# Softmax probabilities with the ten offsets innermost, in a fused attention and FFN block

### What does this kernel compute?

```python
# mask: token i sees i and i - 1, i - 2, i - 4, ..., i - 256
qkv = layernorm(x) @ W_qkv + b_qkv                    # 16 heads of 8
attn = softmax(where(mask, q @ k.T * 8 ** -0.5, -inf))
x = x + layernorm((attn @ v) @ W_proj + b_proj)
n = layernorm(x); n_prev = n shifted by one token (zeros first)
r = sigmoid((mu_r * n + (1 - mu_r) * n_prev) @ W_r.T)
k = (mu_k * n + (1 - mu_k) * n_prev) @ W_k.T
return x + layernorm(r * (square(relu(k)) @ W_v.T))
```

### Which lines change?

`prob` goes from (offset, token) to (token, offset): the ten offsets of a token are neighbours. Subtraction, exponential, sum and multiplication go through it in that order, and the transposes read one offset of 128 tokens with a step of ten elements (40 bytes). Beside that the slots of the first pair and of the last two are written out, one semaphore per batch of the pair takes the place of a shared one for `qk_ready`, `pv_dve` and `pv_pool`, several functions wait each time and no longer only at their first call, and the numbers of filler matmuls (`keep_clock`) at the beginning and the end differ.

```diff
-        prob = sb("prob", [P, NO, P + PAD])
+        prob = sb("prob", [P, P + PAD, NO])
@@ GpSimd
-                nc.gpsimd.tensor_tensor(prob[:, :, HALVES[h]], prob[:, :, HALVES[h]],
-                                        inv[:, HALVES[h]].unsqueeze(1).broadcast_to([P, NO, P // 2]), ALU.mult)\
+                nc.gpsimd.tensor_tensor(prob[:, HALVES[h], :], prob[:, HALVES[h], :],
+                                        inv[:, HALVES[h]].unsqueeze(2).broadcast_to([P, P // 2, NO]), ALU.mult)\
                   .then_inc(prob_ready, 1)
...
-                if n == 0:
-                    pool.wait_ge(probT_ready, nth(pair, s))
-                value_single(nc.gpsimd, par, s, PV_POOL[n][0]).then_inc(pv_pool, 1)
+                pool.wait_ge(probT_ready, nth(pair, s))
+                value_single(nc.gpsimd, par, s, PV_POOL[n]).then_inc(pv_pool[s], 1)
@@ VectorE
-                nc.vector.tensor_tensor(prob[:, :, HALVES[h]], sc_ps[:, 0:NO, HALVES[h]],
-                                        mx[:, HALVES[h]].unsqueeze(1).broadcast_to([P, NO, P // 2]), ALU.subtract)\
+                nc.vector.tensor_tensor(prob[:, HALVES[h], :], sc_ps[:, 0:NO, HALVES[h]].rearrange("p o t -> p t o"),
+                                        mx[:, HALVES[h]].unsqueeze(2).broadcast_to([P, P // 2, NO]), ALU.subtract)\
                   .then_inc(shifted, 1)
...
-                nc.vector.tensor_reduce(total[:, HALVES[h]], prob[:, :, HALVES[h]].rearrange("p o t -> p t o"), AX.X, ALU.add)\
+                nc.vector.tensor_reduce(total[:, HALVES[h]], prob[:, HALVES[h], :], AX.X, ALU.add)\
                   .then_inc(sum_ready, 1)
@@ ScalarE
-                nc.scalar.activation(prob[:, :, HALVES[h]], prob[:, :, HALVES[h]], ACT.Exp, scale=SCALE).then_inc(exp_ready, 1)
+                nc.scalar.activation(prob[:, HALVES[h], :], prob[:, HALVES[h], :], ACT.Exp, scale=SCALE).then_inc(exp_ready, 1)
@@ TensorE
-                    last = nc.tensor.transpose(sc_ps[:, w, :], prob[:, n, a:a + P], ident)
-                last.then_inc(probT_ps, 1)
+                    done = nc.tensor.transpose(sc_ps[:, w, :], prob[:, a:a + P, n], ident)
+                done.then_inc(probT_ps, 1)
```

More of the change, by code:

```diff
@@ L161, in attention_ffn_block @@
         k_ps, k_ready, q_done, v_ps, v_ready = sem("k_ps"), sem("k_ready"), sem("q_done"), sem("v_ps"), sem("v_ready")
-        qk_ready = sem("qk_ready")
+        qk_ready = [sem(f"qk_ready{s}") for s in range(2)]
         scores_ready = sem("scores_ready")
@@ L167, in attention_ffn_block @@
         probT_ready = sem("probT_ready")
-        pv_dve, pv_pool = sem("pv_dve"), sem("pv_pool")
+        pv_dve, pv_pool = [sem(f"pv_dve{s}") for s in range(2)], [sem(f"pv_pool{s}") for s in range(2)]
         att_ps, att_ready, y_ps = sem("att_ps"), sem("att_ready"), sem("y_ps")
@@ L192, in pairs, with count @@
             return q * 2 + (par + 1)
-        def moved(pair):
+        def count(pair, each, rank):
             q, par = pair
-            return len(PV_MOVED) if isinstance(q, int) and 2 * q + par == PAIRS - 1 else 0
+            return (2 * q + par) * each + rank
         def halves(pair, h):
@@ L204, in attention_ffn_block, with schedule @@
         first = (0, 0)
-        def schedule(engine, begin, slot):
+        second, seventh, eighth = (0, 1), (PAIRS // 2 - 1, 0), (PAIRS // 2 - 1, 1)
+        def schedule(engine, begin, slot, end):
             begin()
@@ L211, in schedule @@
                 slot((q, 1), (q, 0), (q - 1, 1))
-            last = PAIRS // 2 - 1
-            slot(None, (last, 1), (last, 0))
-            slot(None, None, (last, 1))
+            end()
         def pos(j):
@@ L356, in begin @@
                   .then_inc(first_coef, 1)
-                slot((0, 1), first, None)
+                normalize_probabilities(first, 0)
+                normalize_probabilities(first, 1)
+                coef1(second)
+                value_products(first, 0, 0)
+                value_products(first, 0, 1)
+                value_products(first, 0, 2)
+                value_products(first, 0, 3)
+                value_products(first, 0, 4)
+                value_products(first, 0, 5)
+                value_products(first, 1, 0)
+                value_products(first, 1, 1)
+                value_products(first, 1, 2)
+                value_products(first, 1, 3)
+                value_products(first, 1, 4)
+                coef3(first, 0)
+                value_products(first, 1, 5)
+                residual1(first, 0)
+                coef2(first, 0)
+                coef3(first, 1)
+                residual1(first, 1)
             def coef2(pair, s):
@@ new lines, in slot @@
+                value_products(b, 0, 1)
+                value_products(b, 0, 2)
+                value_products(b, 0, 3)
+                value_products(b, 0, 4)
+                coef4(c, 0)
+                value_products(b, 0, 5)
+                value_products(b, 1, 0)
+                value_products(b, 1, 1)
+                value_products(b, 1, 2)
+                value_products(b, 1, 3)
+                coef4(c, 1)
+                value_products(b, 1, 4)
+                coef3(b, 0)
+                value_products(b, 1, 5)
@@ new lines, in slot, with end @@
+                residual1(b, 0)
+                residual2(c, 0)
+                coef2(b, 0)
+                coef3(b, 1)
+                residual2(c, 1)
+                residual1(b, 1)
+            def end():
+                coef2(seventh, 1)
+                normalize_probabilities(eighth, 0)
+                normalize_probabilities(eighth, 1)
+                value_products(eighth, 0, 0)
+                value_products(eighth, 0, 1)
+                value_products(eighth, 0, 2)
+                coef4(seventh, 0)
+                value_products(eighth, 1, 0)
+                value_products(eighth, 1, 1)
+                value_products(eighth, 1, 2)
+                coef4(seventh, 1)
+                coef3(eighth, 0)
+                residual1(eighth, 0)
+                residual2(seventh, 0)
+                coef2(eighth, 0)
+                coef3(eighth, 1)
+                residual2(seventh, 1)
+                residual1(eighth, 1)
+                coef2(eighth, 1)
+                coef4(eighth, 0)
+                coef4(eighth, 1)
+                residual2(eighth, 0)
+                residual2(eighth, 1)
@@ L453, in _ @@
+            schedule(pool, begin, slot, end)
         @block.vector
@@ L544, in score_products @@
                             ALU.add, ALU.mult)
-                last.then_inc(qk_ready, 1)
+                last.then_inc(qk_ready[s], 1)
             def subtract_max(pair, h):
-                if h == 0:
-                    dve.wait_ge(scores_ready, pairs(pair))
+                dve.wait_ge(scores_ready, pairs(pair))
                 nc.vector.tensor_reduce(mx[:, HALVES[h]], sc_ps[:, 0:NO, HALVES[h]].rearrange("p o t -> p t o"), AX.X, ALU.max)\
@@ L566, in value_products, with value_products_moved @@
                 q, par = pair
-                if n == 0 and s == 0:
-                    dve.wait_ge(probT_ps, pairs(pair))
+                dve.wait_ge(probT_ps, pairs(pair))
                 for m in PV_DVE[n]:
[L570 to L575, removed]
+                    done = value_direct(par, s, m)
+                done.then_inc(pv_dve[s], 1)
+            def value_products_moved(s, n):
+                dve.wait_ge(probT_ready, nth(eighth, s))
+                value_single(nc.vector, 1, s, PV_POOL[n]).then_inc(pv_dve[s], 1)
             def mix(pair, s):
@@ L630, in slot @@
[L630 to L637, removed]
+                value_products(c, 1, 1)
+                score_products(b, 0, 0)
+                score_products(b, 0, 1)
+                score_products(b, 0, 2)
+                statistics_x(f, 0)
+                score_products(b, 1, 0)
+                score_products(b, 1, 1)
@@ new lines, in slot @@
+                score_products(b, 1, 2)
+                subtract_max(b, 0)
+                mix(c, 0)
+                subtract_max(b, 1)
+                invert_sum(b, 0)
+                invert_sum(b, 1)
+                statistics_x(f, 1)
+                gate(c, 0)
+                mix(c, 1)
+                value_products(b, 0, 0)
+                statistics_u(c, 0)
+                value_products(b, 0, 1)
+                value_products(b, 1, 0)
+                gate(c, 1)
+                statistics_u(c, 1)
@@ new lines, in end @@
+            def end():
+                value_products(seventh, 1, 1)
+                score_products(eighth, 0, 0)
+                score_products(eighth, 0, 1)
+                score_products(eighth, 0, 2)
+                score_products(eighth, 1, 0)
+                score_products(eighth, 1, 1)
+                score_products(eighth, 1, 2)
+                subtract_max(eighth, 0)
+                mix(seventh, 0)
+                subtract_max(eighth, 1)
+                invert_sum(eighth, 0)
```

(289 more changed lines are left out.)

293 lines of the change are left out of this document (45 added, 248 removed).

### Where does the old version spend its time?

One profiled execution on the slowest core, in us unless ns is written; L12 is line 12 of the kernel. 1 busy time (PEld: TensorE's weight loads), 2 busy tenths in 40 slices (PEclk: granted clock), 3 DMA queues, 4 the chain that ended last, 5 costly groups with the idle time before them and its releaser, 6 DMA issues.

```text
span 333.7 us, 6625 instructions
## 1 busy us (share of the span) xinstructions
PE 287.3 (86%) x2181; PEld 219.0 (66%) x2181; DVE 269.1 (81%) x693; ACT 242.6 (73%) x686; POOL 247.1 (74%) x347
## 2 busy tenths in 40 slices
PE   6899799799987999789978998799978997897750
PEld 6547777398745885578637874588457864797640
DVE  5898968889889898989889888989798978791141
ACT  1312357977898689976897789869997689658961
POOL 6100994589986998599868998699859986696514
PEclk9999999989999999999999999999999999999995
DMA  7110003000310011100310031001010011000101
GB/s 173 79 65 0 2 0 130 0 1 2 128 48 18 0 63 63 63 0 0 126 63 0 0 126 55 8 0 63 0 63 0 1 65 63 3 0 3 63 0 63
DMA packets 7217, 13.33 MB, mean 40 GB/s; under 512 B 1312, under 2 KB 2080, under 8 KB 7200
## 3 DMA queue, kind: packets, MB, share of 16 engines
q1 hardware_dynamic: 5216, 8.85, 7.6%
q10 hardware_dynamic: 1984, 4.26, 3.6%
HBM read 4.72 MB, written 4.19 MB: 27 GB/s over the span
## 4 chain that ended last, share of the span: by engine, by line
POOL 52%; ACT 17%; PE 11%; DVE 11%; issue 6%; DMA 1%; POOLq 1%; DVEq 0%; ACTq 0%
POOL pv L238 27%; POOL ln_rstd L327 8%; ACT xn L748 5%; POOL prob L384 5%; ACT xn L659 4%; POOL x L401 3%; DVE total L560 2%; PE sc_ps L870 2%; ACT yn L662 2%; ACT yn L739 2%; POOL ln_rstd L370 2%; PE at_ps L894 2%; DVE qk L542 2%; DVE xk L583 2%; POOL ln_rstd L362 2%
## 5 line engine op out<-in xcount | busy, mean ns | idle before, releaser
L542 DVE SCALAR_TENSOR_TENSOR qk<-q_ps,b_col,k_sb 128x512 f32<-128x512 f32 (+2 forms) x192 | 102.2, 608 | 12.2 <-PE q_ps L857 12.2
L238 POOL TENSOR_TENSOR pv<-probT,v_sb 128x512 f32<-128x512 f32 (+2 forms) x118 | 98.5, 870 | 2.3 <-ACT probT L699 2.3
L894 PEld LDWEIGHTS at_ps<-ident,pv 128*128 128x128 f32 x640 | 72.4, 141 | 18.3 <-issue 9.0
L894 PE MATMUL at_ps<-ident,pv 128*128 128x128 f32 x640 | 80.7, 273 | 1.7 <-POOL pv L238 1.7
L384 POOL TENSOR_TENSOR prob<-prob,inv 128x640 f32<-128x640 f32 x16 | 24.7, 1545 | 30.5 <-DVE inv L563 30.2
L229 DVE TENSOR_TENSOR pv<-sc_ps,v_sb 128x512 f32<-128x512 f32 x64 | 40.0, 677 | 2.1 <-PE sc_ps L879 1.7
L870 PE MATMUL sc_ps<-qk,head_sum 128*32 128x512 f32 (+1 forms) x384 | 38.4, 526 | 1.1 <-DVE qk L542 1.1
L362 POOL TENSOR_TENSOR ln_rstd<-ln_var,minus_half 128x4 f32<-128x4 f32 x16 | 16.3, 1018 | 22.5 <-ACT xn L748 22.5
L659 ACT ACTIVATE un<-u,ln_shift,ln_rstd 128x128 f32<-128x128 f32 x64 | 26.4, 485 | 8.8 <-POOL ln_shift L378 8.8
L916 PE MATMUL xk_ps<-wr_cur,xe 128*128 128x128 f32 x128 | 26.4, 290 | 4.7 <-ACT v_sb L689 3.9
L327 POOL TENSOR_TENSOR ln_rstd<-ln_veps,minus_half 128x4 f32<-128x4 f32 (+1 forms) x23 | 28.4, 1233 | 1.8
(11 more groups left out here) (103 smaller groups left out, 605.8 us busy)
## 6 DMA issues: line engine op xcount, KB each, us to landing
x_sb<-in_L_attn_x SPq DMA_DIRECT2D x16, 256.0 KB, 2.8
x_res<-x_sb ACTq DMA_DIRECT2D x8, 512.0 KB, 2.9
out<-o_sb SPq DMA_DIRECT2D x7, 512.0 KB, 2.8
out<-o_sb SPq DMA_DIRECT2D x2, 256.0 KB, 2.0
w_qkv<-in_L_attn_W_qkv SPq DMA_DIRECT2D x1, 192.0 KB, 3.9
w_proj<-in_L_attn_W_proj SPq DMA_DIRECT2D x1, 64.0 KB, 3.9
bp_all<-in_L_attn_b_proj ACTq DMA_DIRECT2D x1, 64.0 KB, 5.3
w_ffn<-in_L_ffn_W_r SPq DMA_DIRECT2D x1, 64.0 KB, 4.7
```

Source lines behind the costliest of these rows:

```text
L238: last = eng.tensor_tensor(pv[s][:, n, js:js + blocks, :].rearrange("p j (h d) -> p (j h) d", d=DH), probT[s][:, w, jt * H:(jt + blocks) * ...
L542: last = nc.vector.scalar_tensor_tensor(qk[s][:, n, jt, pt], q_ps[:, jt, pt], b_col[:, 0:1], k_sb[s][:, js, ps], ALU.add, ALU.mult)
L894: last = nc.tensor.matmul(at_ps[s][:, jt, :], pv[s][:, m, js, :], ident2[:, P - a:2 * P - a], start=start and m == groups[n][0] and jt == ...
```

### How fast was the old version?

| | |
|---|---|
| median of 3 runs | 335.4 us (335.36 to 336.44) |
| profiled execution | 335.49 us, span 333.7 us |
| PE busy | 287.3 us (86%) |
| DVE busy | 269.1 us (81%) |
| ACT busy | 242.6 us (73%) |
| POOL busy | 247.1 us (74%) |
| chain that ended last | POOL 52%, ACT 17%, PE 11%, DVE 11%, issue 6% |

### What was expected?

One softmax per pair of batches was taken to bound the kernel. Value products 0.5 us earlier over eight pairs gave 4 us, less 1 us for extra waits: 332.5 us predicted, range 327 to 342.

### What happened to the run time?

Change in run time: -2.5%.

| | before | after |
|---|---|---|
| median | 335.41 us (335.36 to 336.44) | 326.98 us (326.76 to 328.64) |
| ratio | | 0.9749, 95% interval 0.9717 to 0.9782 |
| profiled execution: time, span | 335.49, 333.7 us | 328.64, 326.9 us |
| PE, DVE, ACT, POOL busy | 287.3, 269.1, 242.6, 247.1 us | 292.6, 263.7, 242.7, 241.3 us |

The kernel is 2.5% faster, 8.4 us. The profiled execution of the changed kernel is one of its longer ones; its tail is taken up further down.

What follows compares the result with a forecast made beforehand.

Steps and rivals of the forecast that it cites:

- The size of the two operations: VectorE's sum falls from 1229 ns to about 818, 0.41 us twice; GpSimd's multiplication from 1545 to at most 1350, 0.2 twice.
- The subtraction: VectorE's difference in the softmax keeps its 824 ns, since the maximum already reads PSUM with that stride.
- What the coefficients wait for: Layer norm coefficients on GpSimd, before the value products: inputs measured by VectorE behind the last reciprocal; 0.8 us earlier.
- The strided weight load: TensorE's transposes load elements 40 bytes apart: each load 82 ns longer, the twelve 1.0 us longer per pair.
- my sum: Per pair: coefficients 0.8 us earlier, ScalarE's copy about 0.8 + 0.2 - 1.0, so nothing; value products start 0.5 us earlier.
- The copy's error: ScalarE's copy, ready near 181.67 before the change, was to come about 0.8 + 0.2 - 1.0 us earlier, so nothing.
- my coefficients: GpSimd's layer norm coefficients, ending near 182.19 before the change, were to come 0.8 us earlier.
- a stride that costs nothing: Exception for the transposes' weight loads: with a free stride the coefficients bound and the time is near 328 us.
- the extra waits: Waits written into every engine's program, some with a register's value: 1 us off the total gain.

### Why was the prediction wrong?

I had predicted 332.5 us, 3 us faster; measured were 327.0, 8.4 us faster. The direction was right and the size was not.

**Main cause.** The time comes from the new order of `prob` alone. With only that the kernel took 327.0 us; with everything else of the change and the old order 335.1, against 335.3. In each pair of batches the way from the softmax's first sum to GpSimd's first value product became 1.20 us shorter (7.83 to 6.63), and the pairs follow each other by that much sooner, 34.9 us instead of 36.1. Of the 1.20, 0.89 is VectorE's two sums over neighbours (1229 to 785 ns each), 0.26 GpSimd's second multiplication (1545 to 1289 ns), and the rest is small change of the layer norm coefficients behind. GpSimd's first multiplication runs beside the second sum; had it stayed as long as it was, it would have held the second one up, so its saving is needed and adds nothing of its own.

Eight times 1.20 would be 9.6 us. In the profiled execution of the kernel with the new order alone two slots lost 0.6 and 0.7 of it (35.53 and 35.62 us instead of 34.9), where TensorE's granted clock fell to 0.50 shortly before the transposes; that leaves 8.3, about what this kernel gained.

**The size of the two operations: right.** I took 818 ns for the sum, from the maximum over as many elements; it took 785. I took at most 1350 ns for the multiplication, from the value products that also repeat one operand innermost; it took 1289. The subtraction should stay and did (824, 825).

**What the coefficients wait for: wrong, the multiplication left out.** Before its value products GpSimd works out coefficients of the next pair's layer norm. I let these come 0.8 us earlier, by both sums, through the statistics that VectorE takes behind the second reciprocal, and gave the multiplication no part in it. Both sums do count, with 0.89. But it is the second multiplication that carries this on, and not the statistics: GpSimd runs in order and has both multiplications ahead of the coefficients. In the kernel before the statistics were ready at 179.00, and the second multiplication ended at 179.45. It starts less than 0.1 us behind the second reciprocal in both kernels, and its own saving of 0.26 comes on top. So the coefficients start 1.15 us earlier, counted from the start of the first sum, and end 1.20 earlier. The statistics came 0.89 us earlier (4.65 us behind the start of the first sum, then 3.76) and are still ready first, by little.

Shortening one thing at a time bears this out. The first sum alone gave 3.5 us, the second alone 1.8, both multiplications alone 2.0. The second sum gives less alone because the full-length first multiplication then ends last, and shorter multiplications alone give only the second's saving, because the first's turns into a longer wait (0.12 to 0.38 us) for the second reciprocal. Together these are 7.3 us, and the new order gave 8.3: with both shortened, the second sum counts in full.

**The strided weight load: wrong, more than four times too dear.** The value products also wait for ScalarE's copy of the transposed probabilities. I gave the twelve weight loads of the transposes 1.0 us more, by what the strided sum paid for each element over the maximum. Each load grew by about that much (141 to 208 ns, where I had 82 more), but they overlap each other, and the twelve took 1.51 us instead of 1.29: 0.22 us, not twelve times 67 ns. With that the copy is ready at 176.09, 0.29 us ahead of the end of the coefficients, and where the granted clock stays up the stride costs nothing: with packed loads in place of the strided ones the pairs still follow each other by 34.95 us. The forecast read the time of one instruction as if it were the pace of a row of them. The trace of the kernel before said it already: twelve loads of 141 ns in 1.29 us, 108 ns apart.

So both things that the products wait for were put too late. Counted from the start of the first sum, the coefficients came 1.2 us earlier where I had 0.8, and the copy 0.98 (7.32 us before, 6.34 after) where I had nothing. The products start when the later of the two is there, which made my sum 0.5 us a pair. The copy's error hides the other: with the right copy and my coefficients it would have been 0.8, and the missing multiplication is most of the last 0.4.

For a stride that costs nothing I had named 328 us, and had it as the exception. That figure doesn't follow from my own terms: eight times 0.8 us gives 329.0, and with 1 us for the extra waits 330.0. That it lies close to the 327.0 measured is luck.

**The extra waits: charged 1 us, cost none that shows.** With the old order and all of the rest the kernel took 335.1 us, ratio 0.9993 (0.9983 to 1.0003).

The Trainium skill, SBUF — State Buffer, section Door 1: The DMA port swizzle, says that each access that goes on to another 16-byte line of SBUF pays a penalty. The trace agrees for VectorE (a sum with a step of 768 bytes 1229 ns, over neighbours 785) and for one weight load (208 ns at 40 bytes, 141 packed), and shows that for the row of loads little of it is left.

### What carries over to other kernels?

When an engine does an operation and then the next thing in its order, ask whether that next thing waits for its data or for the engine: here the end of the statistics (179.00) and of the multiplication (179.45) stood in the timeline of the kernel before. Savings in two operations that feed each other in halves do not add up one by one: what a shorter sum gives depends on whether the multiplication of the first half is done when the second reciprocal comes. A chain of waits follows one way back, and a second one that ends at almost the same time is not in it, so look at both in the timeline. And cost a change of an operand's stride by the time of the whole row of instructions, start to end, not by the duration of one.

### What did the runs show of the hardware?

A strided read does not cost every engine the same. VectorE's sum from SBUF took 1229 ns with a step of 768 bytes and 785 over neighbours, while its difference from PSUM took 824 ns in rows and 825 with a step of 512 bytes. GpSimd's product of 640 elements took 1545 ns with a second operand that changes with each element and 1289 with one that stays for ten; the order of its other operand and of its output changed as well, and no run separates these.

VectorE and GpSimd hold each other up in the tail, in the last pair, where VectorE does value products that GpSimd does elsewhere. The groups of these products with 256 elements on VectorE, in the kernel before and then in the changed one:

```profile
L238 DVE TENSOR_TENSOR pv<-probT,v_sb 128x256 f32<-128x256 f32 x4 | 1.5, 412 | 0.0
```

```profile
L236 DVE TENSOR_TENSOR pv<-probT,v_sb 128x256 f32<-128x256 f32 x4 | 3.3, 854 | 0.0
```

The mean doubled with the same operands, because two of the four met GpSimd's work and took about 1.3 us each. In such a tail VectorE's five products take 1.76 us longer (3.79 for 2.03), which is about the 1.8 us by which the kernel with packed weight loads came out slower than the one with the new order alone. The two cases differ by about 0.1 us in who starts first; what tips it was not tested. By the Trainium skill, GPSIMD Engine Reference, section Key points, GpSimd shares its SBUF interfaces with VectorE and contends with VectorE's instructions that have two SBUF inputs. The traces agree: `probT` and `v_sb` are both in SBUF, and the products that read `sc_ps` (39.9 and 40.0 us for 64 in both kernels) did not change.

TensorE's granted clock fell in single slots of the changed kernel. Stretches of two microseconds (us, TensorE busy, granted clock, DMA share, GB/s):

```profile
130.00:132.00 2.00, 1.18 (x11) 1.00 0.44 171
132.00:134.00 2.00, 1.12 (x2) 1.00 0.24 91
134.00:136.00 2.00, 1.71 (x10) 0.72 0.00 0
136.00:138.00 2.00, 2.00 (x11) 0.50 0.00 0
138.00:140.00 2.00, 2.00 (x19) 0.93 0.00 0
```

TensorE had been busy for 2.30 of the 4 us from 130 to 134, then ran at 0.50 of its clock, that is at 1.2 of 2.4 GHz, for more than 3 us; that slot took 35.6 us instead of 34.9. The new layout is not its cause. The kernel before has such a fall as well (0.57 on average from 66 to 70 us), and so has every kernel with the old layout that was run: with everything else of the change near 103 and 284 us, with the first sum shortened near 103 and 281, with the second sum or the multiplication shortened near 103, 175 and 247. What a fall costs does differ: with the old layout the slots around 103 us lost at most 0.2 us, while with the new one, where the probabilities are ready sooner after the fall, the twelve loads start 0.9 us behind the second multiplication instead of 0.05, and the slot loses 0.6 to 0.7 us. Why one slot has it and its neighbours with the same work do not stays open.
